# Layer norms in halves of 128 tokens, with all the orders of the work laid out anew

## The edit

Each half's norm now has its own aggregation, eps addition and root: `norm_stats` no longer waits for the second half, `root` takes a half, and `norm_apply` waits for its own half's root. The number of `bn_aggr` stays, and there are twice as many eps additions (16 for 8) and roots, each on one column for two. All the order tables are replaced, and so are the bank tables and the slots of the 42 warm matmuls. Of the tables, the diff below shows POOL_AT, STATS_AT, APPLY_AT and WARM_AT; the others (scores, exponentials, values, experts, singles) are cut. In SCALAR_AT, which is cut too, the copies w1_hi 3, 4 and 5 move from the slots 1335, 1393 and 1605 to 780, 841 and 1096, ahead of the first M norm.

```diff
-STATS_AT = {('0', 0, 0): 147, ('0', 0, 1): 155, ('0', 1, 0): 268, ('0', 1, 1): 276, ('M', 0, 0): 1404, ('M', 0, 1): 1413,
-    ('M', 1, 0): 1958, ('M', 1, 1): 2014, ('1', 0, 0): 2855, ('1', 0, 1): 2863, ('1', 1, 0): 4047, ('1', 1, 1): 4055,
-    ('F', 0, 0): 4986, ('F', 0, 1): 4994, ('F', 1, 0): 5275, ('F', 1, 1): 5283}
+STATS_AT = {('0', 0, 0): 147, ('0', 0, 1): 170, ('0', 1, 0): 245, ('0', 1, 1): 343, ('M', 0, 0): 1408, ('M', 0, 1): 1431,
+    ('M', 1, 0): 1968, ('M', 1, 1): 1994, ('1', 0, 0): 2840, ('1', 0, 1): 2863, ('1', 1, 0): 4047, ('1', 1, 1): 4070,
+    ('F', 0, 0): 4995, ('F', 0, 1): 5057, ('F', 1, 0): 5290, ('F', 1, 1): 5313}
...
 APPLY_AT = {
-    ('0', 0): [217, 227],
-    ('0', 1): [345, 355],
-    ('M', 0): [1474, 1484],
-    ('M', 1): [2075, 2173],
-    ('1', 0): [2925, 2935],
-    ('1', 1): [4126, 4136],
-    ('F', 0): [5056, 5066],
-    ('F', 1): [5345, 5355],
+    ('0', 0): [199, 227],
+    ('0', 1): [299, 396],
+    ('M', 0): [1467, 1484],
+    ('M', 1): [2061, 2143],
+    ('1', 0): [2906, 2916],
+    ('1', 1): [4099, 4122],
+    ('F', 0): [5047, 5110],
+    ('F', 1): [5349, 5365],
 }
...
-POOL_AT = {('values', 0): 26, ('pack0', 1): 45, ('top', 0): 118, ('root0', 0): 187, ('root0', 1): 309, ('values', 1): 335,
-    ('w1_lo', 0): 564, ('pack1', 0): 613, ('w1_lo', 1): 686, ('top', 1): 735, ('rootM', 0): 1445, ('w1_lo', 2): 1471,
-    ('w1_lo', 3): 1520, ('w1_lo', 4): 1569, ('w1_lo', 5): 1633, ('entmax', 0): 1816, ('w1_lo', 6): 1956, ('rootM', 1): 2046,
-    ('w1_lo', 7): 2072, ('entmax', 1): 2721, ('root1', 0): 2895, ('x2_bias', 0): 2952, ('rope_q', 0): 3195, ('root1', 1): 4087,
-    ('ffn_weights', 0): 4113, ('x2_bias', 1): 4189, ('rope_q', 1): 4268, ('rootF', 0): 5027, ('rootF', 1): 5316}
+POOL_AT = {('pack0', 1): 26, ('top', 0): 99, ('root0a', 0): 176, ('root0b', 0): 199, ('root0a', 1): 274, ('values', 1): 294,
+    ('values', 0): 313, ('root0b', 1): 373, ('w1_lo', 0): 617, ('w1_lo', 1): 713, ('top', 1): 762, ('w1_lo', 2): 798,
+    ('w1_lo', 3): 847, ('pack1', 0): 896, ('w1_lo', 4): 969, ('rootMa', 0): 1437, ('rootMb', 0): 1460, ('entmax', 0): 1814,
+    ('rootMa', 1): 1997, ('w1_lo', 5): 2017, ('w1_lo', 6): 2066, ('rootMb', 1): 2115, ('w1_lo', 7): 2494, ('entmax', 1): 2617,
+    ('ffn_weights', 0): 2744, ('root1a', 0): 2870, ('root1b', 0): 2893, ('x2_bias', 0): 2933, ('rope_q', 0): 3229,
+    ('root1a', 1): 4076, ('root1b', 1): 4099, ('x2_bias', 1): 4139, ('rope_q', 1): 4264, ('rootFa', 0): 5024, ('rootFb', 0): 5087,
+    ('rootFa', 1): 5319, ('rootFb', 1): 5342}
...
-WARM_AT = [35, 39, 48, 56, 65, 74, 82, 91, 100, 108, 117, 126, 134, 143, 247, 251, 300, 480, 544, 591, 599, 640, 645, 808, 1435,
-    1440, 1448, 4110, 4114, 4156, 4161, 4349, 4388, 4455, 5292, 5296, 5461, 5528, 5532, 5559, 5563, 5572]
+WARM_AT = [35, 39, 56, 74, 91, 108, 126, 143, 160, 177, 195, 203, 212, 220, 247, 251, 359, 547, 595, 602, 652, 816, 820, 865, 972,
+    1439, 1443, 4106, 4120, 4124, 4133, 4250, 4479, 4933, 5135, 5267, 5295, 5537, 5541, 5568, 5572, 5581]
...
@@ -459,7 +460,7 @@
             "pack_cleared": [[sem(f"pack_cleared{l}{b}") for b in range(B)] for l in range(2)],
             **{n: {k: sem(f"{n}_{k}") for k in NORMS} for n in ("ln_step", "ln_var", "ln_rstd", "xn_made")}}
 
-        LN_STEPS = 2 * TC
+        LN_STEPS = 2
         ENT_ROOT = TC + 8
         ENT_STEPS = ENT_ROOT + 9
 
@@ -855,10 +856,11 @@
         def _(pool):
             g = nc.gpsimd
 
-            def root(n, b):
-
-                pool.wait_ge(S["ln_var"][n], b + 1)
-                g.tensor_tensor(rstd[n][b][:, :], var_eps[n][b][:, :], rsqrt_power[:, :], ALU.pow).then_inc(S["ln_rstd"][n], 1)
+            def root(n, b, c):
+
+                pool.wait_ge(S["ln_var"][n], TC * b + c + 1)
+                at = slice(c, c + 1)
+                g.tensor_tensor(rstd[n][b][:, at], var_eps[n][b][:, at], rsqrt_power[:, at], ALU.pow).then_inc(S["ln_rstd"][n], 1)
 
             def rope_sum(b):
 
@@ -904,7 +906,7 @@
             for s in range(SLOTS):
                 for name, b in POOL_IN.get(s, ()):
                     if name[:4] == "root":
-                        root(name[4], b)
+                        root(name[4], b, "ab".index(name[5]))
                     elif name == "entmax":
                         for c in range(TC):
                             ent_root(b, c)
@@ -946,18 +948,16 @@
                 else:
                     made = {"M": "J0", "F": "J1"}[n] + "ab"[c]
                     dve.wait_ge(freed(made, b), freed_count(made, b))
+                done = LN_STEPS * (TC * b + c)
                 v.bn_stats(stats[n][b][:, c, :], x[:, c * P:(c + 1) * P]).then_inc(S["ln_step"][n], 1)
-                if c == 0:
-                    return
-                for c in range(TC):
-                    dve.wait_ge(S["ln_step"][n], LN_STEPS * b + TC)
-                    v.bn_aggr(mean_var[n][b][:, c, :], stats[n][b][:, c, :]).then_inc(S["ln_step"][n], 1)
-                dve.wait_ge(S["ln_step"][n], LN_STEPS * (b + 1))
-                v.tensor_scalar(var_eps[n][b][:, :], mean_var[n][b][:, :, 1], EPS, None, ALU.add).then_inc(S["ln_var"][n], 1)
+                dve.wait_ge(S["ln_step"][n], done + 1)
+                v.bn_aggr(mean_var[n][b][:, c, :], stats[n][b][:, c, :]).then_inc(S["ln_step"][n], 1)
+                dve.wait_ge(S["ln_step"][n], done + LN_STEPS)
+                v.tensor_scalar(var_eps[n][b][:, c:c + 1], mean_var[n][b][:, c, 1:2], EPS, None, ALU.add).then_inc(S["ln_var"][n], 1)
 
             def norm_apply(n, b, c):
                 x = {"0": x0, "M": x1, "1": x2, "F": x3}[n][b]
-                dve.wait_ge(S["ln_rstd"][n], b + 1)
+                dve.wait_ge(S["ln_rstd"][n], TC * b + c + 1)
                 v.tensor_scalar(xn[b][:, c * P:(c + 1) * P], x[:, c * P:(c + 1) * P], mean_var[n][b][:, c, 0:1],
                                 rstd[n][b][:, c:c + 1], ALU.subtract, ALU.mult).then_inc(S["xn_made"][n], 1)
```

More of the change, by code:

```diff
@@ L83 @@
 EXPS_AT = {
[4 rows of a table removed]
[4 rows of a table added]
 }
 EXP_BANKS = {
[4 rows of a table removed]
[4 rows of a table added]
 }
 VALUES_AT = {
[L98 to L101, removed]
+    (0, 0): [724, 890, 1027, 1125],
+    (0, 1): [1282, 1373, 1513, 1616],
+    (1, 0): [4039, 4311, 4538, 4644],
+    (1, 1): [4814, 5018, 5050, 5087],
 }
 VALUE_BANKS = {
[L105 to L108, removed]
+    (0, 0): [6, 1, 6, 6],
@@ L109 @@
+    (0, 1): [5, 1, 5, 7],
+    (1, 0): [3, 3, 7, 7],
+    (1, 1): [6, 5, 2, 1],
 }
 HIDDEN_AT = {
[4 rows of a table removed]
[4 rows of a table added]
 }
 HIDDEN_BANKS = {
-    (0,): [1, 5, 4, 3, 7, 4, 5, 6, 1, 2, 5, 2, 5, 1, 0, 6, 2, 6, 7, 4, 3, 1, 6, 3, 6, 2, 6, 7, 5, 3, 3, 6],
-    (1,): [0, 3, 1, 4, 3, 0, 5, 7, 0, 7, 5, 2, 2, 3, 7, 3, 7, 6, 3, 2, 0, 1, 1, 0, 4, 2, 4, 2, 4, 2, 6, 1],
+    (0,): [3, 2, 1, 1, 6, 2, 5, 1, 7, 2, 7, 4, 4, 0, 5, 0, 3, 7, 5, 2, 5, 2, 1, 6, 4, 7, 2, 3, 4, 1, 0, 4],
+    (1,): [2, 0, 7, 5, 4, 1, 3, 4, 3, 5, 3, 5, 0, 5, 0, 2, 3, 6, 0, 1, 7, 6, 3, 2, 5, 2, 0, 4, 5, 7, 5, 3],
@@ L121 @@
 }
 RESULTS_AT = {
[4 rows of a table removed]
[4 rows of a table added]
 }
 RESULT_BANKS = {
-    (0,): [7, 3, 4, 0, 4, 1, 0, 5],
-    (1,): [4, 6, 1, 5, 3, 3, 1, 0],
-}
-SINGLE_AT = {('P0xa', 0): 232, ('P0xb', 0): 242, ('P0k', 0): 263, ('P0q', 0): 282, ('P0v', 0): 304, ('k00', 0): 337,
[14 rows of a table removed]
-SINGLE_BANKS = {('P0xa', 0): 7, ('P0xb', 0): 3, ('P0k', 0): 5, ('P0q', 0): 0, ('P0v', 0): 3, ('k00', 0): 6, ('q00', 0): 5,
[12 rows of a table removed]
+    (0,): [3, 1, 2, 4, 3, 0, 7, 1],
+    (1,): [2, 7, 1, 4, 0, 1, 0, 0],
+}
+SINGLE_AT = {('P0xa', 0): 229, ('P0xb', 0): 242, ('P0k', 0): 264, ('P0q', 0): 282, ('P0v', 0): 300, ('P0xa', 1): 317,
[14 rows of a table added]
@@ L165 @@
+SINGLE_BANKS = {('P0xa', 0): 3, ('P0xb', 0): 1, ('P0k', 0): 6, ('P0q', 0): 5, ('P0v', 0): 4, ('P0xa', 1): 0, ('k02', 0): 1,
[12 rows of a table added]
 MAXIMA_AT = {
[4 rows of a table removed]
[4 rows of a table added]
 }
 PROBS_AT = {
[4 rows of a table removed]
[4 rows of a table added]
 }
 HEADS_AT = {
[L180 to L183, removed]
+    (0, 0): [769, 935, 1085, 1170],
+    (0, 1): [1389, 1472, 1612, 1661],
+    (1, 0): [4084, 4365, 4583, 4689],
+    (1, 1): [4880, 5080, 5097, 5131],
 }
 RELUS_AT = {
[4 rows of a table removed]
[4 rows of a table added]
 }
@@ L193 @@
 GATINGS_AT = {
-    (0,): [2102, 2127, 2153, 2373, 2579, 2642, 2690, 2802],
-    (1,): [3215, 3241, 3266, 3450, 3636, 3785, 3883, 4026],
-}
-SCALAR_AT = {('P0xa', 0): 250, ('P0xb', 0): 260, ('P0k', 0): 296, ('P0q', 0): 313, ('P0v', 0): 339, ('q00', 0): 373,
[4 rows of a table removed]
-    ('Mxa', 1): 2321, ('Mxb', 1): 2328, ('P1xa', 0): 2975, ('P1xb', 0): 2997, ('rope_k', 0): 3206, ('rope_q', 0): 3233,
[5 rows of a table removed]
-VECTOR_AT = {('places', 0, 0): 237, ('places', 0, 1): 245, ('places', 0, 2): 253, ('places', 0, 3): 260, ('places', 0, 4): 302,
[3 rows of a table removed]
```

(51 more changed lines are left out.)

## The computation

```python
def _layernorm(x, axis=-1, eps=1e-05):
    m = jnp.mean(x, axis=axis, keepdims=True)
    v = jnp.var(x, axis=axis, keepdims=True)
    return (x - m) / jnp.sqrt(v + eps)

x = L0_attn_q
x = x + attn0(_layernorm(x))   # 16 heads of 8, softmax over 256 keys, output projection
x = x + moe(_layernorm(x))     # 8 experts 128 -> 512 -> 128 with ReLU, all run for every token,
                               # weighted by entmax (alpha 1.5) of x @ Wr + br
x = x + attn1(_layernorm(x))   # qkv with bias, rotary embedding, softmax, output projection
x = x + ffn(_layernorm(x))     # silu(x Wg^T) * (x Wu^T), hidden 384, back to 128; int weights / 127
```

## The kernel as it stood

| what | value |
|---|---|
| time before, two runs | 149.45 and 154.33 us (median 151.89) |
| the profiled execution | 150.06 us, its span 148.3 us (slowest core, 7) |
| spans of the 8 cores | 145.3, 146.8, 146.8, 145.3, 145.2, 147.1, 145.2, 148.3 us |
| their mean granted TensorE clock | 1.0, 0.988, 0.988, 1.0, 1.0, 0.988, 1.0, 0.977 |
| PE busy, core 7 | 139.9 us, 94% (of it warm matmuls 14.4 us) |
| DVE, ACT, POOL busy, core 7 | 96.9, 88.6, 33.5 us |
| core 7, window 24 to 28 us | PE busy 3.71 of 4 us, granted clock 0.70 |
| core 7, window 40 to 44 us | PE busy 3.02 of 4 us, granted clock 0.83 |
| core 7, window 44 to 48 us | PE busy 4.00 of 4 us, granted clock 0.74 |
| core 0, window 36 to 40 us | PE busy 2.01 of 4 us, granted clock 1.00 |
| core 0, window 40 to 44 us | PE busy 4.00 of 4 us, granted clock 1.00 |

### Profiler output for the unedited kernel

The page is one execution under the profiler, slowest core; times in us unless marked ns, Lnnn a source line. Parts: engine busy times, 40 slices in busy tenths (PEclk is TensorE's granted clock), DMA queues, the critical chain, the costliest instruction groups (busy, mean ns, idle before and its releaser), DMA issues.

```text
span 148.3 us, 3335 instructions; the slowest of 8 cores (145.2 to 148.3 us)
## 1 busy us (share of the span) xinstructions
PE 139.9 (94%) x1254; PEld 110.0 (74%) x1254; DVE 96.9 (65%) x257; ACT 88.6 (60%) x180; POOL 33.5 (23%) x40
## 2 busy tenths in 40 slices
PE   7999989999589998999999999999989999999985
PEld 2587545565277997999999999999837765665872
DVE  5779999588831547532732691694698799954761
ACT  3179758399774467464365356352871986898440
POOL 8232910000843385000083020000073000010100
PEclk9999999599977999999999999999999999999999
DMA  6699989700000000000000005000000000000011
GB/s 92 165 248 304 361 178 309 283 14 0 2 4 0 0 4 0 0 0 0 4 0 0 4 17 198 0 7 0 0 0 4 0 0 0 4 4 0 0 35 35
DMA packets 4350, 8.45 MB, mean 57 GB/s; under 512 B 368, under 2 KB 2672, under 8 KB 4336
## 3 DMA queue, kind: packets, MB, share of 16 engines
q1 hardware_dynamic: 4336, 8.25, 19.6%
HBM read 6.41 MB, written 0.26 MB: 45 GB/s over the span
## 4 chain that ended last, share of the span: by engine, by line
PE 76%; DVE 16%; ACT 3%; issue 3%; POOL 1%; ACTq 0%
PE pair L645 18%; PE pair L617 8%; DVE top L969 8%; PE pair L605 6%; PE pair L629 6%; PE pair L630 5%; PE pair L633 5%; PE pair L582 4%; PE pair L595 3%; DVE xn L961 3%; PE pair L702 3%; PE pair L684 3%; PE pair L671 2%; PE pair L709 2%; ACT probs L761 2%
## 5 line engine op out<-in xcount | busy, mean ns | idle before, releaser
L761 ACT ACTIVATE hidden<-pair,second 128x256 f32<-128x256 f32 x64 | 28.3, 473 | 24.6 <-PE pair L633 22.4
L969 DVE TENSOR_REDUCE top<-pair 128x4 f32<-128x1024 f32 x32 | 38.1, 1220 | 4.0 <-PE pair L582 3.6
L761 ACT ACTIVATE probs<-pair 128x1024 f32<-128x1024 f32 x32 | 31.7, 1024 | 5.8 <-PE pair L595 5.5
L645 PE MATMUL pair<-w,hidden 128*128 128x128 f32 x256 | 35.0, 275 | 0.0
L645 PEld LDWEIGHTS pair<-w,hidden 128*128 128x128 f32 x256 | 31.9, 191 | 0.2
L629 PE MATMUL pair<-xM_hi,w_hi 128*128 128x256 f32 x64 | 22.1, 345 | 0.0
L617 PE MATMUL pair<-probs,val 128*32 128x256 f32 x256 | 18.1, 409 | 0.7 <-DVE top L969 0.5
L633 PE MATMUL pair<-xM_lo,w_hi 128*128 128x256 f32 x64 | 18.4, 288 | 0.0
L630 PE MATMUL pair<-xM_hi,w_lo 128*128 128x256 f32 x64 | 18.3, 287 | 0.0
L605 PE MATMUL pair<-warm 128*128 128x512 bf16 x42 | 14.4, 441 | 1.1 <-DVE warm L1149 1.0
L983 DVE SCALAR_TENSOR_TENSOR x<-pair,gates,x 128x128 f32<-128x128 f32 x32 | 9.7, 345 | 8.6 <-PE pair L645 8.1
(11 more groups left out here) (118 smaller groups left out, 185.3 us busy)
## 6 DMA issues: line engine op xcount, KB each, us to landing
w<-in_w SPq DMA_DIRECT2D x8, 512.0 KB, 8.9
pack<-qk_parts SPq DMA_DIRECT2D x6, 256.0 KB, 3.5
third<-in_third SPq DMA_DIRECT2D x1, 898.0 KB, 11.8
wgu<-in_wgu SPq DMA_DIRECT2D x1, 384.0 KB, 11.1
first<-in_first SPq DMA_DIRECT2D x1, 256.5 KB, 4.3
x<-in_x SPq DMA_DIRECT2D x2, 128.0 KB, 3.4
out<-x SPq DMA_DIRECT2D x2, 128.0 KB, 1.9
wd<-in_wd SPq DMA_DIRECT2D x1, 192.0 KB, 11.2
```

The source lines that it names most:

```text
L645: last = mm(banks[WORK_BANKS["result", b, e][0]][:, tile * P:(tile + 1) * P], hidden[:, (NCH * b + c) % RING, tile * P:(tile + 1) * P], w2 ...
L761: return nc.scalar.activation(dst, src, func, **kw)
L969: v.tensor_reduce(top[b][:, g, :, columns_of].rearrange("p c j -> p j c"), pair_banks("score", l, b, g, p), AX, ALU.max).then_inc(S["max_d ...
```

## Measured

Run time went down by 2.1%.

The kernel after takes 147.13 us (median of 11 runs) against 150.59 us (median of 10 runs of the kernel before). The ratio is 0.9791, with a 95% interval of 0.9752 to 0.983: faster by 2.1%, with the border of 2% inside the interval, so that a gain of over 2% is likely but not settled. The profiled execution took 147.01 us, its slowest core a span of 145.1 us; before, these were 150.06 and 148.3 us.

The account below looks back on a forecast made before the run. TensorE was taken as busy nearly everywhere except the first M norm, where VectorE's xn writes held it up; the slowest core sets the time. 150.06 - 1.8 - 1.7 = 146.6, stated as 146.3 us, range 144.7 to 149.3.

Parts of the forecast that it names:

- The step on the M norm: First M norm: without w_lo beside them, both xn writes take 0.34 us instead of 1.29 us, giving back 1.9 us.
- All cores gain about 1.8 us: Every core: 1.9 us from the xn writes and 0.2 us from moved weight conversion, against 0.3 us of added work.
- the term for all the work that the new order adds: 0.17 us more VectorE and 0.69 us more GpSimd per norm, and a last slot 9 later: together 0.3 us.
- The slowest core keeps one fall instead of two: Behind the M norm: a shorter idle stretch spares the slowest core one clock fall, another 1.5 to 1.8 us.
- The prediction's own sum for a kernel with no fall left: Whole kernel: if no core has a clock fall left, the time is 145 us.
- The way to the other side: First attention: moved w_hi and w_lo delay exponentials, thin stretches bring two or three falls, 151.5 us; slower by over 2% 0.06.
- the 0.69 us that the prediction charged: GpSimd: the second root, at 0.69 us each, adds 0.69 us of GpSimd per norm.

## Review

### Why the prediction held, and which two of its steps did not

**The main cause.** The change made the kernel faster, 147.13 us for 150.59 us (ratio 0.9791), because the cores no longer lose TensorE's clock. A fall is a stretch of a few microseconds at a granted clock of 0.50. The slowest core of the profiled execution before had two falls and took 148.3 us; after, no core had one and the slowest took 145.1 us. Over the runs compared, 73 of 120 cores fell before and 1 of 88 after. A fall costs about 1.5 to 2 us: 147.1 us for 145.3 us before, 145.1 us for 143.6 us with the w_lo subtractions held back. The falls had two places, both where TensorE had idle time: the first M norm, where w_lo subtractions on GpSimd made it, and the first attention near 25 us. The change takes away the first by moving three w_lo subtractions: with them back behind the M norm's roots, 22 of 64 cores fell and the time was 148.76 us, ratio 0.9928. It takes away the second with an order that needs four warm matmuls there: without them 12 of 32 cores fell and the time was 148.24 us, ratio 0.9911. As the slowest core counts, either of the two falls, let back in alone, takes away more than half of the gain. What else of the new order keeps the early fall off is open: with w_lo held back and four warm matmuls added in the old order, 10 of 48 cores still fell.

**The step on the M norm held.** The prediction read the slow writes of xn (1.29 us each at the first M norm, 0.34 us elsewhere) as VectorE and GpSimd getting in each other's way, from the three w_lo subtractions that started at the same time. After the change the writes took 0.34 us. Holding back w_lo with one wait, so that GpSimd starts the third of its eight subtractions only when both xn are written, all else as before, gave 0.60 us for both writes, where they had taken 2.50 us, and 1.7 us on the cores without a fall (143.6 us for 145.3 us). That run took 147.03 us, ratio 0.9789, as much as the change gains; that the two agree is chance, as it has a shorter path and still a fall on its slowest core. "Elsewhere" was misread: a third write, in the second sequence's M norm, took 1.30 us beside a w_lo as well. It holds up nothing: it came back (1.36 us) with the M norms made whole in the kernel after, and from the M norm's statistics to the end that kernel took the same 108.6 us. The Trainium skill, page "SBUF — State Buffer", section "Who interferes with whom", says that VectorE's `tensor_scalar` can run in a mode that takes a port pair shared with GpSimd, and that whichever engine issues first keeps it for its whole instruction while the other is blocked. The trace agrees: the first w_lo starts at 38.45 us and xn at 38.52 us, the three w_lo keep their 1.24 us each, and each xn takes 1.29 us, about one w_lo.

**"All cores gain about 1.8 us" failed.** Cores without a fall went from 145.3 to 144.7 us, 0.6 us. The collision was priced rightly: with w_lo held back, 145.3 became 143.6 us. The step that failed is the term for all the work that the new order adds, put at 0.3 us; it cost about 1.1 us (144.7 us for the 143.6 us with w_lo alone held back). Where it was lost shows when the span is split at the start of the first M norm's statistics, in the profiled executions, on cores without a fall. From there to the end the kernel before takes 110.0 us, the kernel after 108.6 us, and the one with only w_lo held back 108.2 us: here the new order gains 1.4 us and gives away 0.4 us. Ahead of that point it loses 0.9 us: the statistics start at 36.2 us in the median for 35.3 us. Of this the four warm matmuls in the first attention are about 0.4 us (without them the start is at 35.8 us, and the median core ends 0.4 us sooner), and the place of the three w_lo subtractions is about as much again (with them back at the M norm, the start is at 35.8 us in the median of all eight cores). These are single executions whose cores spread by about 1 us, so the two shares are rough.

**"The slowest core keeps one fall instead of two" failed as well, the other way.** It keeps none. The prediction looked for the end of the falls behind the M norm only, and did not weigh the four warm matmuls that the new order has at 21 to 26 us, where the old one has one at 20 us. Without these four, 12 of 32 cores fell and the time was 148.24 us.

**That the number came close is luck.** The two errors are of about the same size and opposite: 1.2 us too much gained on every core, and a fall of 1.5 to 2 us left that did not stay. The prediction's own sum for a kernel with no fall left was 145 us. This is the case that came about, and the profiled execution took 147.01 us. Beside the 1.2 us, the slowest core of the kernel after lies 0.4 us behind its median core (145.1 for 144.7 us), where the cores of before without a fall lay within 0.1 us of each other.

**The halves of the norm, named first in the change, are not the cause.** With both M norms made whole again in the kernel after, no core of 32 fell and the median core took 144.6 us for 144.7 us; the time was 147.76 us, with an interval (0.9782 to 0.9896) that overlaps that of the change (0.9752 to 0.983). In the old order the halves help, because the first xn is written before w_lo starts: with nothing but the halves, two runs of the old order took 147.95 and 147.93 us, 6 of 16 cores fell, and cores without a fall ended at 144.9 us for 145.3 us. So they are another way round half of the collision, and with w_lo moved there is none to go round.

**The way to the other side** was that moving w_hi and w_lo into the first attention would delay exponentials and bring new falls. Half of it came about: the first attention did get longer, by the 0.9 us above, though no run shows that exponentials are what w_lo delayed. The falls did not come: the three w_lo that run there between 20.8 and 26.3 us bring none in the kernel after (1 of 88 cores fell).

### What to carry to other kernels

Look up one operation in all its places: where its duration jumps by a factor of 3 or 4 with the same shape, find what another engine was running at that moment, and move that instead of shortening the chain. Then ask whether the path goes through it: of three slow writes here, two cost 1.7 us together and the third nothing that can be seen. One wait on GpSimd was worth as much here as a new order of 3,300 instructions. Split the span at a point that all cores pass: a change can gain behind it and lose ahead of it, and the sum hides both. On eight cores the time is that of the unluckiest core, so count the falls of TensorE's clock core by core and run by run; a stretch that costs 0.6 us of path can cost 1.5 us more in the clock behind it. Two places where the clock falls have to be cleared together, as either alone sets the slowest core. A warm matmul that pushes back work that another engine waits for can undo itself: behind four of them, added to the old order, TensorE had a new wait of 0.81 us and the clock still fell.

### What the runs showed of the hardware

- With nearly the same idle time one core falls and another doesn't; what decides it is open. Core 0 of the kernel before was busy 0.40, 0.33 and 0.28 us in the three microseconds where core 1 was busy 0.44, 0.33 and 0.24 us; core 1 fell to 0.50 (of the two levels 2.4 and 1.2 GHz, the lower one) behind them, and core 0 stayed at 1.00. With w_lo held back and four warm matmuls added, core 2 fell after windows of 0.42 and 0.77 us, and core 4 went through 0.28 and 0.91 us without one. The granted clock inside a fall is 0.50. The Trainium skill, page "TensorE: Matmul & The Clock Gate", part 1, section "What's actually happening", says that the clock has two states, full and half, set by how busy the engine has been; the 0.50 agrees.
- The early fall came without a long gap. On core 7 before it came after waits of half a microsecond and less: busy 0.50 us in the window from 21 us, 0.87 and 0.84 us in those from 24 us, and 0.50 of the clock from 26 us.
- An xn write beside w_lo took 3.8 times as long (1291 ns for 340 ns), while w_lo itself kept its length: 3.72 us for three beside it, and 1.27 us each where nothing ran against them.
- A root of one column takes GpSimd 0.55 us and one of two columns 0.70 us, so that two for one cost 0.46 us more of GpSimd per norm (1.16 us for both) and not the 0.69 us that the prediction charged.
